# Two weight products in half-precision terms, and one ScalarE copy moved behind a count

## The edit

In the first step the two weight matrices are split once at the start into a high and a low half-precision part, scaled by 256; their full-precision copies land in tiles that are used for other things later (`z` and the second `e_of`). The transposed features `x_t` are split in each turn, scaled by 16, on ScalarE and VectorE. Each weight product becomes twelve half-precision matmuls (high-high, high-low, low-high over four row blocks), and the copies out of PSUM undo the scales. The queries' stage moves to another address. In the second step `keep_high(3)` stands behind `count_above(1)` instead of ahead of it.

```diff
 EXP_TOP = 1025.0
+U_SCALE, X_SCALE = 256.0, 16.0
...
     v, v_half = m.f32(164, D), m.f16(166, 2, D)
-    keep_sb, next_sb = m.f32(168, KT, D), m.f32(176, KT, D)
+    u_half, u_in_sb = [m.f16(168, KT, 2, D), m.f16(176, KT, 2, D)], [m.f32(152, KT, D), m.f32(144, KT, D)]
+    x_t_half = m.f16(188, 2, D)
     at = m.f16(184, 2, 2, 4 * P)
...
     ratios = m.norm[:, :, :].rearrange("p a b -> p (a b)")[:, 0:STEPS]
-    q_stage = m.f32(188, P, parts=64)
+    q_stage = m.f32(199.5, P, parts=64)
     top8, sums8, cross8, ones8 = wide[:, 0:8], wide[:, 8:16], wide[:, 16:24], m.ones[:, 0:8]
...
-        u_in, ready, q_landed = sem("u_in"), sem("ready"), [sem(f"q_landed{k}") for k in range(2)]
+        u_in, u_high, u_low = [sem(f"u_in{k}") for k in range(2)], sem("u_high"), sem("u_low")
+        x_t_high, x_t_low = sem("x_t_high"), sem("x_t_low")
+        ready, q_landed = sem("ready"), [sem(f"q_landed{k}") for k in range(2)]
         logits, picked, maxed, exp_done, cand_done, consts = (sem("logits"), sem("picked"), sem("maxed"), sem("exp_done"),
...
                             sp.dma_start(q_ring[part:part + 64, t, :], queries_of(q_in, t)).then_inc(q_landed[t], 16)
-                    sp.dma_start(keep_sb, u_keep.rearrange("(k p) n -> p k n", p=P)).then_inc(u_in, 16)
-                    sp.dma_start(next_sb, u_next.rearrange("(k p) n -> p k n", p=P)).then_inc(u_in, 16)
+                    for k, source in enumerate((u_keep, u_next)):
+                        sp.dma_start(u_in_sb[k], source.rearrange("(k p) n -> p k n", p=P)).then_inc(u_in[k], 16)
                     return
...
                                              ALU.mult, ALU.subtract).then_inc(at_low, 1)
+
+            def turn_low(p):
+                if exists(p, -1):
+                    dve.wait_ge(x_t_high, p)
+                    dve.scalar_tensor_tensor(x_t_half[:, 1, :], x_t, X_SCALE, x_t_half[:, 0, :], ALU.mult,
+                                             ALU.subtract).then_inc(x_t_low, 1)
...
                     pick(p + 2, lane)
+                turn_low(p)
                 dve.wait_ge(voted, p + 1)
...
                     pick(1, 1)
+                    for k in range(2):
+                        dve.wait_ge(u_high, k + 1)
+                        dve.scalar_tensor_tensor(u_half[k][:, :, 1, :], u_in_sb[k], U_SCALE, u_half[k][:, :, 0, :],
+                                                 ALU.mult, ALU.subtract).then_inc(u_low, 1)
                 elif exists(p, 0):
...
                         split_low(p, g)
+                    turn_low(p)
             turns(dve, turn, NT)
...
             act.activation(xs[:, 0:1], m.minus_half[:, :], ACT.Exp)
+
+            for k in range(2):
+                act.wait_ge(u_in[k], 16)
+                act.activation(u_half[k][:, :, 0, :], u_in_sb[k], ACT.Copy, scale=U_SCALE).then_inc(u_high, 1)
...
                     wait(act, cut_done, p)
+                    if isinstance(p, int) and p == 0:
+                        act.wait_ge(u_low, 2)
                     act.activation(e_of[1 - lane], ps_logits, ACT.Exp, bias=of(1 - lane, NEG_MAX),
...
                     wait(act, y_stored, (p - 2) * 16)
-                    act.activation(y, ps_u, ACT.Copy).then_inc(y_kept, 1)
+                    act.activation(y, ps_u, ACT.Copy, scale=1.0 / (U_SCALE * X_SCALE)).then_inc(y_kept, 1)
                 if exists(p, -1):
...
                     wait(act, v_low, p - 2)
-                    act.activation(v, ps_u, ACT.Copy).then_inc(v_kept, 1)
+                    act.activation(v, ps_u, ACT.Copy, scale=1.0 / (U_SCALE * X_SCALE)).then_inc(v_kept, 1)
                     act.wait_ge(v_kept, p - 1)
...
                     wait(act, next_done, p - 1)
+                    wait(act, x_t_low, p - 1)
                     act.activation(x_t, ps_t[0], ACT.Copy).then_inc(x_t_kept, 1)
+                    act.wait_ge(x_t_kept, p)
+                    act.activation(x_t_half[:, 0, :], x_t, ACT.Copy, scale=X_SCALE).then_inc(x_t_high, 1)
                 if exists(p, 0):
...
+                def weigh(which, first, final):
+                    for k in range(first, final):
+                        for i, (a, b) in enumerate(((0, 0), (0, 1), (1, 0))):
+                            last = pe.matmul(ps_u, x_t_half[:, a, k * P:(k + 1) * P], u_half[which][:, k, b, :],
+                                             start=k == 0 and i == 0, stop=k == KT - 1 and i == 2)
+                    return last
+
                 def keep_product(half):
                     if half == 0:
-                        pe.wait_ge(x_t_kept, p - 1)
+                        pe.wait_ge(x_t_low, p - 1)
                         wait(pe, v_kept, p - 2)
-                        if isinstance(p, int) and p == 2:
-                            pe.wait_ge(u_in, 32)
-                    for k in (2 * half, 2 * half + 1):
-                        last = pe.matmul(ps_u, x_t[:, k * P:(k + 1) * P], keep_sb[:, k, :], start=k == 0, stop=k == KT - 1)
+                    last = weigh(0, 2 * half, 2 * half + 2)
                     if half == 1:
...
                     pe.wait_ge(y_kept, p - 1)
-                    for k in range(KT):
-                        last = pe.matmul(ps_u, x_t[:, k * P:(k + 1) * P], next_sb[:, k, :], start=k == 0, stop=k == KT - 1)
-                    last.then_inc(next_done, 1)
+                    weigh(1, 0, KT).then_inc(next_done, 1)
                 if exists(p, -1):
...
                 keep_high(2)
+                count_above(1)
                 keep_high(3)
-                count_above(1)
                 sum_above(1)
```

## What the kernel has to compute

```python
for s in range(STEPS):                       # STEPS = 2
    A = _adj_from_feats(Xa, W1, W2, W3)      # softmax over the top 0.9 of each row's probability
    Xf = R @ Xf                              # R: row-normalised adjacency
    Xa = A @ Xa
    Z = Z + (Xf @ U1s[s] + Xa @ U2s[s])
```

## The kernel as it stood

| what | us |
|---|---|
| time, median of 3 runs | 2425.99 (2425.42 to 2428.23) |
| profiled execution: its own time | 2423.52 |
| profiled execution: span | 2421.6 |
| 760 to 1300 (first step): busy TensorE, VectorE, ScalarE | 495.19, 326.48, 152.43 of 540 |
| 1300 to 1850 (in the second step): the same | 410.75, 443.35, 394.14 of 550 |

### Profiler output for the unedited kernel

The page is one execution under the profiler, slowest core; times in us unless marked ns, Lnnn a source line. Parts: engine busy times, 40 slices in busy tenths (PEclk is TensorE's granted clock), DMA queues, the critical chain, the costliest instruction groups (busy, mean ns, idle before and its releaser), DMA issues. The chain is left out here.

```text
span 2421.6 us, 29999 instructions
## 1 busy us (share of the span) xinstructions
PE 2022.5 (84%) x9099; PEld 901.4 (37%) x9099; DVE 1507.1 (62%) x4286; ACT 1075.8 (44%) x1261; POOL 333.2 (14%) x493
## 2 busy tenths in 40 slices
PE   3969999997655899999993778787878767999999
PEld 1542222222233444444441333333333333444444
DVE  4128999995456766666642888888888858222311
ACT  1427777773123233332324776767767715311100
POOL 0001111110621111111111010101000008000120
PEclk9979999998877999999996889898999888999999
DMA  5411011002751000000005000000000018020001
GB/s 217 143 56 42 1 35 35 1 0 88 278 211 47 21 31 30 26 30 30 29 28 196 1 20 10 20 10 20 10 20 10 18 60 297 9 91 0 0 31 39
DMA packets 58977, 135.54 MB, mean 56 GB/s; under 512 B 6696, under 2 KB 13736, under 8 KB 54760
## 3 DMA queue, kind: packets, MB, share of 16 engines
q1 hardware_dynamic: 58576, 133.80, 15.6%
q10 hardware_dynamic: 288, 0.52, 0.1%
HBM read 95.44 MB, written 38.86 MB: 55 GB/s over the span
## 5 line engine op out<-in xcount | busy, mean ns | idle before, releaser
L533 DVE SCALAR_TENSOR_TENSOR arena<-arena,scratch 128x1024 f32<-128x1024 f32 x256 | 312.8, 1285 | 37.8 <-ACT arena L510 37.8
L510 ACT ACTIVATE arena<-arena,scratch 128x1024 f32<-128x1024 f32 x256 | 273.1, 1138 | 94.0 <-PE banks L582 83.8
L576 PE MATMUL banks<-arena,scratch 128*64 128x512 f32 x1024 | 240.0, 608 | 33.3 <-DVE arena L533 26.5
L1559 ACT ACTIVATE scratch<-arena 128x2048 int8<-128x2048 f32 x80 | 160.0, 2000 | 71.7 <-DVE arena L1446 69.4
L1243 PE MATMUL banks<-arena 128*128 128x512 f16 x768 | 175.2, 381 | 12.5 <-DVE arena L1087 12.5
L1638 PE MATMUL banks<-arena 128*128 128x512 f16 x768 | 173.8, 379 | 0.1
L1565 ACT ACTIVATE scratch<-arena 128x2048 int8<-128x2048 f32 x80 | 160.0, 2000 | 2.1
L1675 PE MATMUL banks<-arena 128*128 128x512 f16 x512 | 115.8, 385 | 40.9 <-ACT arena L1585 40.9
L576 PEld LDWEIGHTS banks<-arena,scratch 128*64 128x64 f32 x1024 | 68.7, 138 | 201.3 <-issue 140.6
L582 PE MATMUL banks<-arena,ones 128*32 128x512 f32 x1024 | 123.1, 598 | 0.0
L1261 PE MATMUL banks<-arena 128*128 128x512 f16 x512 | 116.9, 382 | 1.6 <-ACT arena L1179 1.6
(11 more groups left out here) (316 smaller groups left out, 3414.4 us busy)
## 6 DMA issues: line engine op xcount, KB each, us to landing
arena<-in_adj_t SPq DMA_DIRECT2D x16, 1024.0 KB, 4.9
arena<-in_adj SPq DMA_DIRECT2D x16, 1024.0 KB, 8.7
arena<-u_rows SPq DMA_DIRECT2D x4, 2048.0 KB, 9.7
mean_rows<-arena SPq DMA_DIRECT2D x16, 512.0 KB, 5.8
x_rows<-arena SPq DMA_DIRECT2D x32, 256.0 KB, 3.2
y_rows<-arena SPq DMA_DIRECT2D x32, 256.0 KB, 2.0
arena<-y_rows SPq DMA_DIRECT2D x32, 256.0 KB, 3.0
arena<-mean_rows SPq DMA_DIRECT2D x16, 512.0 KB, 5.7
```

The source lines that it names most:

```text
L510: act.activation(weights[:, slot * 4 + q, :], u_all[r % 2][:, q, :], ACT.Exp, bias=bias).then_inc(exp_done, 1)
L533: dve.scalar_tensor_tensor(w, w, d_at(m.dst_floor, t, quad * 4 + q), m.adj_t[:, t, half * HALF:(half + 1) * HALF], ALU.max, ALU.mult).then ...
L576: pe.matmul(ps_sum[pair][64 * q:64 * q + 64, c * BANK:(c + 1) * BANK], own[:, slot, (2 * pair + q) * HD:(2 * pair + q + 1) * HD], weights[ ...
L1559: act.activation(junk, e_of[nxt], ACT.Sign, bias=of(nxt, NEG_C), accum_out=of(nxt, SIGNS)).then_inc(signed, 1)
```

## Timing with the edit

The edit saved 1.5% of the run time.

| | before | after |
|---|---|---|
| time, median of 4 runs, us | 2425.70 (2423.61 to 2428.23) | 2386.34 (2385.69 to 2394.59) |
| ratio of the times, 95% interval | | 0.9845 (0.9822 to 0.9869) |
| span of the profiled execution, us | 2421.6 | 2384.7 |
| first step: queries' load to first vote read | 39.20 | 45.00 |
| first step: first to last vote read (15 turns) | 459.60 | 447.30 |

The kernel became 39.4 us faster by the medians, and 37.6 us by the ratio of the times. The lower five rows are differences of start times in the two traces: +5.8, -12.3, -2.8, 0.0 and -30.9 us, together -40.2 us. Before the first step's load the profiled execution of after is 2.8 us behind, in code that was not changed (in the experiments' traces that load starts between 758.5 and 762.3 us, before at 756.9), and behind the last vote it loses another 0.5 us; so the spans differ by 36.9 us.

A forecast was written before the change was run, and what follows sets the result against it. First step bound by TensorE between attention product and vote, second by VectorE's chain behind ScalarE's second sum. 28.7 + 13.6 - 5.7 = 36.6 us, less 1.5, gives 2391 us; 2376 to 2406, 8 times in 10.

The forecast's parts named there:

- the second count of the second step: Second step: a count of some 2.2 us fits ScalarE's gap, sum ends about 2.05 us earlier; 14 turns, about 28.7 us.
- The second weight product: First step, between first attention product and vote: 3.60 us becomes 2.75 us, 0.85 us a turn, 13.6 us over 16 turns.
- the first weight product: First step: its shortening brings nothing inside the loop, since TensorE waits there for the cut and for VectorE's split.
- The split in each turn: First step: about 0.6 us on ScalarE and 0.7 us on VectorE, falling into VectorE's 4.12 us wait for the vote.
- The start: Start of first step: splitting the weights loses 5.7 us, 4.7 by VectorE's subtractions and about 1 by ScalarE's copies.
- The edges: Edges and the last turn: 1.5 us taken off the summed gain of 36.6 us.
- The way to slower: First step: denser work lowers clock, half-precision matmuls lose 0.85 us, second step's gain given back; 2432 us; slower chance 0.03.

## Afterwards

### Why the prediction was right

**The main cause of the outcome** is the second count of the second step: with ScalarE's fourth copy put behind that count and nothing else changed the kernel became 28.6 us faster by the ratio of the times, where the whole change gave 37.6 us by its ratio (39.4 by the medians). In the kernel before, ScalarE stood idle for 2.43 us ahead of its fourth copy, because TensorE had not yet transposed the group; only behind that copy came the second count and sum, and VectorE waited 0.44 + 2.03 us a turn for them. With the count in the gap VectorE waits 0.44 us: 2.03 us a turn, where 2.05 us were forecast. That this lies on the path is shown by the turns, which went from 40.95 to 38.71 us with the order alone. That 2.03 and 2.05 are so close is in part luck: the forecast named only the wait for the second sum, which gave 1.6 us; the other 0.44 us came from the wait for the count just ahead of it.

**The size of that term** was forecast as 14 turns of 2.05 us, 28.7 us. From the first vote read to the last it was 30.9 us with both parts, and in 14 turns, for the last one took 31.42 us in both kernels. The mean of twelve middle turns became 2.22 us shorter: 2.03 us from the count and sum, 0.1 us from the wait for the third copy; where the last 0.1 us lies was not traced.

**The second weight product** was forecast to save 0.85 us a turn, 3.60 to 2.75 us. In eleven middle turns the turn went from 31.02 to 30.15 us, 0.87 us. The Trainium skill, "FP8 and Floating Point Precision", section "TensorE Precision Notes", gives true FP32 four passes through the array. The trace agrees: one full-precision 128x128 block with 512 columns took 0.86 us (two records 0.43 us apart), a half-precision one 0.22 us, so three terms cost three quarters. The sum was 13.6 us for 16 turns. Of the sixteen second products fourteen lie between the first vote read and the last, where 12.3 us came off; the other two lie behind the last vote, where 2.8 us came off. Together that is 15.1 us.

**That the first weight product brings nothing inside the loop** was right: TensorE's wait for VectorE ahead of the first attention product grew from 9.4 to 15.6 us over eleven turns. **The split in each turn** was forecast to vanish in VectorE's wait for the vote, and did: that wait fell from 4.1 to 2.5 us and stayed above zero.

**The start** was forecast to lose 5.7 us, 4.7 us by VectorE's subtractions and 1 us by ScalarE's copies. It lost 5.8 us to the first vote. With the subtractions moved between the first two maxima, 4.8 us of the second exponential's 5.9 us were back; the copies delay the first exponential by 1.1 us.

**The edges** were forecast to take 1.5 us off the gain, and no such loss shows. Behind the last vote of the first step the kernel won 2.8 us, since TensorE no longer waits for a cut there and both products of the last tiles lie on the path: the first weight product, which brings nothing inside the loop, brings its shortening there. From the queries' load of the first step to the last vote read of the second the kernel became 40.2 us shorter by the two traces, where 35.1 (36.6 less 1.5) had been forecast; of the difference 2.2 us are the second step, 1.5 us the first step's products and 1.5 us these edges.

**The way to slower**, a lower clock in the first step that eats the gain, did not come: between the first and the last vote read of that step the granted clock was 0.99 before and after, and over the profiled executions 0.934 before and 0.936 after. But the clock matters more than the forecast said, in the second step. With the attention product's copy moved ahead in the kernel before, so that TensorE's wait of 2.8 us a turn for it went and most of VectorE's wait stayed, the kernel won 7.0 us, where no change was expected: in four of twelve turns TensorE was at 2.4 GHz behind the cut, and the product there took 3.60 us, where it took 4.7 to 5.0 us in the kernel before.

### What to carry to other kernels

When an engine that works in order stands before a wait, look at what stands behind that wait in its program and who waits for it; a piece that is ready and fits into the gap costs little there, and brings nearly its whole length at the other end if another engine waits for that end (here 2.03 us a turn for a count of 2.2 us). A shorter product is worth its shortening only in the stretch in which its engine is the last to arrive; the same products ahead of a wait only lengthen the wait. Work that a change adds once at the start stands in full on the path if it is put in program order ahead of something that others wait for, even when the same engine idles a few us earlier.

### What was not expected of the hardware

After the change the turns of the second step are of two kinds, 38.0 to 38.6 us and 39.5 to 39.9 us. A short and a long one side by side in the changed kernel, the product behind the cut and VectorE's wait for the third copy:

```profile
1591.38 4.20 PE L1676 MATMUL banks<-arena 128*128 128x512 f32 x8
...
1599.27 0.69 DVE L1456 SCALAR_TENSOR_TENSOR arena<-banks,arena 128x512 f16<-128x512 f32 x1 [0.19 <-ACT arena L1577]
...
1629.52 5.60 PE L1676 MATMUL banks<-arena 128*128 128x512 f32 x8
...
1638.81 0.69 DVE L1456 SCALAR_TENSOR_TENSOR arena<-banks,arena 128x512 f16<-128x512 f32 x1 [1.58 <-ACT arena L1577]
```

TensorE idled 3.98 us ahead of the cut in the one and 4.07 us in the other. In the four us behind it the granted clock was 0.63 in the short turn and 0.50 in the long one. VectorE waits 1.39 us longer, and the turns differ by 1.34 us (39.47 and 38.13). This wait, which goes with TensorE's return from 1.2 to 2.4 GHz behind the cut, is 8.6 us over the twelve middle turns; VectorE's largest wait there, 13.2 us, is for its own branch on the vote it has read, and was the same before. The Trainium skill, "TensorE: Matmul & The Clock Gate", section "What's actually happening", says that the rate depends on how busy the engine has been; the rows agree in that the drop follows an idle stretch, but nearly the same idle time led to delays that differ by over 1 us. What the length of the drop hangs on was not tried.
